# Attention of layers 0, 1 and 3: three score banks, one output bank, other places in the step

## What was changed

The scores go through banks 0, 1 and 5 in turn, and head 15 uses bank 1. The scores of a head wait for the maximum of the head that used its bank last, two to four heads earlier. All weighted sums go to bank 4, whose first sum of a half waits for the copy of the half before. In each step PE issues the transposes ahead of the scores. POOL's splits stand at steps 4, 6, 7, 8, 10, 12, 13 and 14 where they stood at every even step, and its copies of the values at 9 and 11 where they stood at 11 and 13. DVE's copies of the output stand one step later; of the final steps the output transposes follow one step later, and the normalization, its transposes and the projection two.

```diff
+        SBANKS = [(0, 1, 5)[k % 3] for k in range(NH - 1)] + [1]
+        SBACK = [min(d for d in range(1, NH) if SBANKS[(k - d) % NH] == SBANKS[k]) for k in range(NH)]
...
         def scores_pe(pe, layer, b, k, r):
-            reached(pe, s.sm, b, NH, k - 1)
+            reached(pe, s.sm, b, NH, k - SBACK[k] + 1)
...
-                mm = pe.matmul(psum[:, k % 2, qt * SEQ:qt * SEQ + n], ...
+                mm = pe.matmul(psum[:, SBANKS[k], qt * SEQ:qt * SEQ + n], ...
...
             if g % 2 == 0:
-                reached(pe, s.oc, b, 2, g // 2 - 1)
+                reached(pe, s.oc, b, 2, g // 2)
...
-                    mm = pe.matmul(psum[32 * j:32 * j + 32, 4 + g // 2, ...
+                    mm = pe.matmul(psum[32 * j:32 * j + 32, 4, ...
...
         PV_AT01 = T_LAG + QUAD
-        OCOPY_AT = (PV_AT01 + QUAD, PV_AT01 + 3 * QUAD - NH)
+        SPLIT_AT = (4, 6, 7, 8, 10, 12, 13, 14)
+        OCOPY_AT = (PV_AT01 + QUAD + 1, PV_AT01 + 3 * QUAD - NH + 1)
         OTRANS_AT = OCOPY_AT[1] + 1
-        YNORM_AT, YTRANS_AT, WO_AT = OTRANS_AT + 1, OTRANS_AT + 3, OTRANS_AT + 5
+        YNORM_AT, YTRANS_AT, WO_AT = OTRANS_AT + 2, OTRANS_AT + 4, OTRANS_AT + 6
...
-                scores_pe(pe, layer, b, k, r)
             if cur if k >= T_LAG else prev:
                 trans_pe(pe, layer, b, k - T_LAG)
+            if cur:
+                scores_pe(pe, layer, b, k, r)
...
-            if later and k % 2 == 0:
-                split_pool(pool, layer, b + 2, k // 2)
-            if nxt and k in (11, 13):
-                values_pool(pool, layer, b + 1, 1 - r, (k - 11) // 2)
+            if later and k in SPLIT_AT:
+                split_pool(pool, layer, b + 2, SPLIT_AT.index(k))
+            if nxt and k in (9, 11):
+                values_pool(pool, layer, b + 1, 1 - r, (k - 9) // 2)
```

More of the change, by code:

```diff
@@ L500, in scores_pe @@
                 n = keys_of(layer, qt)
-                mm = pe.matmul(psum[:, k % 2, qt * SEQ:qt * SEQ + n], q[:, qt * P:(qt + 1) * P], kk[:, 0:n],
+                mm = pe.matmul(psum[:, SBANKS[k], qt * SEQ:qt * SEQ + n], q[:, qt * P:(qt + 1) * P], kk[:, 0:n],
                                start=True, stop=True)
@@ L517, in max_dve @@
                 n = keys_of(layer, qt)
-                ins = dve.tensor_tensor_reduce(Srow[:, k % RS, qt, 0:n], psum[:, k % 2, qt * SEQ:qt * SEQ + n],
+                ins = dve.tensor_tensor_reduce(Srow[:, k % RS, qt, 0:n], psum[:, SBANKS[k], qt * SEQ:qt * SEQ + n],
                                                biasL[:, qt, 0:n], -1.0, 3.0e38, ALU.add, ALU.min,
@@ L617, in pv_pe @@
                     p0 = 2 * P if kt else 0
-                    mm = pe.matmul(psum[32 * j:32 * j + 32, 4 + g // 2, g % 2 * SEQ + q0:g % 2 * SEQ + SEQ],
+                    mm = pe.matmul(psum[32 * j:32 * j + 32, 4, g % 2 * SEQ + q0:g % 2 * SEQ + SEQ],
                                    Vpad[:, r, kt, k, :],
@@ L627, in ocopy_dve @@
             reached(dve, s.ot, b, 1, 0)
-            dve.tensor_copy(OTs[:, 2 * half:2 * half + 2, :], psum[:, 4 + half, :].rearrange("p (g t) -> p g t", g=2)
+            dve.tensor_copy(OTs[:, 2 * half:2 * half + 2, :], psum[:, 4, :].rearrange("p (g t) -> p g t", g=2)
                             ).then_inc(s.oc, 1)
```

## The program it belongs to

```python
q = queries.reshape(B, Sq, H, d).transpose(2, 0, 1, 3)      # H = 16, d = 16
scores = jnp.einsum('hbqd,hbkd->hbqk', q, k) / scale
weights = jax.nn.softmax(scores - NEG_BIAS * mask, axis=-1)  # layer 0
...
probs = jax.nn.softmax(jnp.where(mask, -jnp.inf, scores))    # layer 1, causal
out = jnp.einsum('bhst,bhtd->bhsd', probs, vh)
return out @ Wo.T + bo
...
attn = jnp.einsum('bhqd,bhkd->bhqk', q, k) + attn_bias       # layer 3, q and k normalized
x = x + jnp.tanh(g_xattn[i]) * attention(_layernorm(x), ctx_1024, ...)
```

## The kernel as it stood

| what | value |
|---|---|
| median of 3 runs | 2822.82 us (2822.25 to 2825.64) |
| the profiled execution, own time | 2825.72 us |
| its span | 2824.0 us |
| PE busy | 2366.6 us (84%) |
| DVE busy | 1095.2 us (39%) |
| ACT busy | 954.1 us (34%) |
| POOL busy | 647.5 us (23%) |
| granted clock of PE, mean | 0.919 |

### One profiled run, no edit

One profiled execution on the slowest core, in us unless ns is written; L12 is line 12 of the kernel. 1 busy time (PEld: TensorE's weight loads), 2 busy tenths in 40 slices (PEclk: granted clock), 3 DMA queues, 4 the chain that ended last, 5 costly groups with the idle time before them and its releaser, 6 DMA issues.

```text
span 2824.0 us, 39891 instructions
## 1 busy us (share of the span) xinstructions
PE 2366.6 (84%) x12748; PEld 1730.8 (61%) x12748; DVE 1095.2 (39%) x3421; ACT 954.1 (34%) x2221; POOL 647.5 (23%) x855
## 2 busy tenths in 40 slices
PE   3887587899999976998998799999996599629992
PEld 2564355557777754666665566688883266528882
DVE  5886467211111134455455521010005577502222
ACT  2774366111111113454544321222222277302220
POOL 2761484400000021000000040000005176040104
PEclk7998798899999988999999699999998799659996
DMA  7680674113444432000000210045542466035553
GB/s 140 113 175 17 101 122 78 55 44 114 157 166 166 171 108 69 1 1 2 0 0 1 79 67 32 0 153 195 195 156 67 61 109 99 0 125 192 199 187 123
DMA packets 134382, 271.30 MB, mean 96 GB/s; under 512 B 14096, under 2 KB 118588, under 8 KB 125696
## 3 DMA queue, kind: packets, MB, share of 16 engines
q1 hardware_dynamic: 115840, 117.65, 19.5%
q0 software_dynamic: 18432, 152.33, 14.5%
HBM read 214.04 MB, written 56.36 MB: 96 GB/s over the span
## 4 chain that ended last, share of the span: by engine, by line
PE 68%; POOL 7%; DVE 7%; DMA 7%; issue 6%; ACT 4%; SPq 0%; DVEq 0%; POOLq 0%; ACTq 0%
PE psum L1685 19%; PE psum L1696 12%; PE psum L1500 7%; PE psum L1514 6%; PE psum L1001 3%; PE psum L1046 2%; DMA parts<-HT 2%; PE psum L1113 2%; PE psum L1061 2%; DMA arena<-yrows,Srow 2%; PE psum L558 2%; POOL arena L1658 2%; PE psum L847 2%; PE psum L618 2%; PE psum L994 2%
## 5 line engine op out<-in xcount | busy, mean ns | idle before, releaser
L1685 PE MATMUL psum<-arena 128*128 128x256 f32 (+1 forms) x2400 | 540.6, 384 | 6.1 <-DMA arena<-in_f3r,Srow 4.3
L1685 PEld LDWEIGHTS psum<-arena 128*128 128x128 f32 (+1 forms) x2400 | 441.3, 188 | 96.2 <-issue 22.0
L1696 PE MATMUL psum<-arena 128*128 128x256 f32 x1504 | 348.2, 384 | 0.0
L1696 PEld LDWEIGHTS psum<-arena 128*128 128x128 f32 x1504 | 275.3, 190 | 54.5 <-issue 22.3
L518 DVE CUSTOM_DVE_ANT_0 Srow<-psum,biasL 128x256 f32<-128x256 f32 (+1 forms) x768 | 266.1, 397 | 108.2 <-PE psum L501 101.5
L1751 DVE TENSOR_TENSOR arena<-arena,psum 128x256 f32<-128x256 f32 x224 | 94.2, 421 | 504.2 <-ACT arena L1729 504.2
L571 ACT ACTIVATE PTb<-psum 128x512 f32<-128x512 f32 (+1 forms) x384 | 210.2, 558 | 118.6 <-PE psum L558 116.5
L558 PE MATMUL psum<-ident,Srow 128*128 128x128 f32 x1408 | 225.4, 280 | 25.2 <-POOL Srow L532 11.3
L1641 POOL COPY Srow<-Srow 128x1 uint32 (+1 forms) x64 | 11.9, 186 | 958.7 <-ACT arena L1710 503.2
L501 PE MATMUL psum<-arena 96*128 96x256 bf16 (+1 forms) x768 | 148.5, 277 | 96.1 <-DMA arena<-parts 66.6
L1729 ACT ACTIVATE arena<-psum 128x256 f32<-128x256 f32 x224 | 85.9, 383 | 365.9 <-PE psum L1685 365.8
(11 more groups left out here) (258 smaller groups left out, 3159.3 us busy)
## 6 DMA issues: line engine op xcount, KB each, us to landing
arena<-parts SPq DMA_DIRECT2D x288, 128.0 KB, 6.1
arena<-xrows SPq DMA_DIRECT2D x64, 256.0 KB, 2.8
yrows<-arena SPq DMA_DIRECT2D x64, 256.0 KB, 2.1
parts<-HT SPq DMA_DIRECT2D x32, 384.0 KB, 3.2
parts<-arena SPq DMA_DIRECT2D x16, 384.0 KB, 3.2
xrows<-arena SPq DMA_DIRECT2D x1, 5888.0 KB, 22.7
arena<-in_f2s SPq DMA_DIRECT2D x2, 2180.0 KB, 10.9
arena<-in_w SPq DMA_DIRECT2D x6, 512.0 KB, 3.7
```

The source lines that it names most:

```text
L1685: mm = pe.matmul(psum[0:w, bank + n % 2, 0:GT], wv[:, kc, k * P:k * P + w], XT[:, s, kc, :], start=(kc == 0), stop=(kc == DC - 1))
L1696: mm = pe.matmul(psum[:, 4 + s, t * D:(t + 1) * D], hidT[0:w, k, t * P:(t + 1) * P], d[0:w, k, :], start=(k == 0), stop=(k == nf - 1))
```

## A guess before measuring

No engine was taken as full; the engines lose the rest waiting for each other. Savings of 37 us (2.3 us for each of 16 batches) and 5 us in layer 3, plus 2 us cost, turn 2823 into 2783 us, range 2758 to 2808.

## Measured

Slower: a run takes 0.85% more time than it did.

The changed kernel takes 2842.91 us (median of 5 runs, 2841.83 to 2851.01) against 2822.25 us of the kernel before (median of 5, 2818.07 to 2825.64): a ratio of 1.0085, 95% interval 1.0066 to 1.0103. It is slower by 0.85%, outside the range of the prediction and on the other side.

The account below looks back on a forecast made before the run.

Parts of the forecast that it names:

- three waits: Attention loops: PE's scores for a bank, DVE's output copy for the weighted sums, POOL's first split for the previous batch's store.
- the cost of the moved steps: Ends of the attention loops: the extra steps there were put at 2 us in all.
- the credit of 27 us for the third bank: PE's scores waiting for a bank: half of 2.7 us a batch in layers 0 and 1; layer 3, 0.6 us a batch.
- its sentence on the slower side: Scores behind transposes needing POOL: backlog stalls PE 1 us in each of 24 batches, third bank gives nothing, 2847 us; slower 0.08.
- The credit for POOL's splits: Layers 0 and 1: splits starting at step 4 remove POOL's wait for the store; about 1 us a batch credited.
- The copy one step later: DVE's output copy, waiting 29.7 us, should find sums ready but then meet scores queued behind them; little counts twice.
- A count: Matmuls a batch in layers 0, 1 and 3: 168, 160 and 176, taking about 20.0, 19.4 and 20.2 us.

## Review

### Why the prediction was wrong

The change was forecast to save about 40 us (2783 us, range 2758 to 2808) by freeing three waits; it lost some 20 us (2842.91 against 2822.25 us, ratio 1.0085). The step that failed is the cost of the moved steps, put at 2 us; the credit of 27 us for the third bank failed with it.

**The main cause is where the change put PE's work in the loop: the projection, the order of scores and transposes, and the output transposes. It is shown by undoing each.** With the normalization and projection put back one step, the changed kernel took 2832.82 us (ratio to the kernel before 1.0031, so 0.54% less); with the scores put back ahead of the transposes, 2833.59 us (1.0040, 0.45% less); with both, 2819.33 us (0.9987, no longer slower). With the output transposes alone one step later it took 2830.52 us (1.0024, 0.61% less). Each difference carries some 0.3% either way, so the three can't be ranked, and they overlap (the output transposes are taken up with the copy, below).

- *The final steps.* The prediction costed the moved final steps at 2 us, for "the extra steps at the ends". It never placed them in the loop: the projection moved from step 11 to 13, where a weighted sum stands, and the addition to the residual to step 14, with the copy of the sums. In layer 3 the two jobs of PE take 2.8 us, DVE gets no scores for 2.91 us, then PE waits 1.39 us for DVE. Layer 3's scores took 180.3 us against 163.5 before; with the normalization and projection back one step, 166.8, and PE's waits for maxima there fell from 8.8 to 2.1 us. Part of it is the clock: after that wait the granted clock was 0.82 over 5 us, so in part at the half level, and the sixteen matmuls of a weighted sum took 1.94 us where they took 1.07. With the normalization and projection back the clock stayed at 1.00 in layer 3 from 2260 to 2430 us. An estimate of the shares: from 2265 to 2430 us the changed kernel's clock was below 1.00 in five stretches of 5 us (0.82, 0.83, 0.66, 0.99, 0.67), which lacks about 5 us of full-speed time at most; and PE's waits for other engines between the first and last scores of the layer fell from 23.6 to 17.4 us. That is some 11 of the 13.5 us.
- *The order in the step.* The prediction saw this only as a way for POOL's backlog to stop PE, in its sentence on the slower side (2847 us, near the measured time, but by another mechanism). The wait was for ACT: the transposes of a head need the exponential two heads earlier, ACT's exponential stands behind a subtraction that needs a maximum, and the maximum needs scores that now leave PE later in the step. In layer 0 (80 to 225 us), undoing the order took ACT's wait for maxima from 9.0 to 1.0 us, PE's wait for exponentials from 11.7 to 6.2 us, and the scores from 158.1 to 151.3 us. The Trainium skill, "PSUM — Partial Sum Buffer", section "Engine vs sequencer instructions", says that ScalarE's queue is a strict FIFO and that matmuls start in program order; the trace agrees, in that the order in PE's program alone moved those 5.5 us of waiting at the transposes.

**The credit for the third bank was wrong: 27 us expected, none measured.** The prediction took half of 43.3 us in layers 0 and 1 and 5 us in layer 3. The row of 43.3 us is of PE's weight load (PEld). PE's matmuls themselves waited 17.5 us there in the same stretch, 60 to 440 us; for the rest PE was still working on earlier ones.

```profile
PE psum L501 <- DVE nmax L518: 17.5, 38, 0.7
```

The Trainium skill, "TensorE: Matmul & The Clock Gate", section "Part 2: What happens when you issue a matmul", says that only weight loads are pulled ahead of running matmuls; the trace agrees, in that the weight load's wait is over twice the matmuls'. And even the matmuls' wait was not time: with the banks alone in the kernel before it fell from 27.6 to 14.4 us over the three layers, the transposes' waits for POOL and ACT rose by 13.7 us, and the time stayed (2821.80 against 2820.28 us, ratio 1.0002, interval 0.9987 to 1.0017).

**The credit for POOL's splits was right in its mechanism and near in size.** About 16 us were expected, for starting the splits later so that POOL no longer waits for the store and PE no longer for POOL. With POOL's new places alone the kernel before took 2810.51 us (ratio 0.9955, 0.45% or 12.7 us; 9.8 us between the medians), and PE's waits for POOL at the transposes went from 17.4 to 1.8 us. The place was off: layer 1 gave 7.7 us, layer 3, which was credited nothing for it, 2.5 us, and layer 0 only 1.1 us; why so little there is open.

**The copy one step later did what was said, but the other side of it was missed.** DVE's wait at the copy went from 40.6 to 0.4 us. The prediction said that DVE would then meet the scores behind the sums; it did not see that the output transposes still stand only one step behind the copy, which now comes after one maximum more. PE waits there 25.0 us, 3.7 us before. With the output transposes alone one step later the wait was 10.1 us and 0.61% came back. Part of this wait is of the order in the step: with the order undone it was 17.0 us. That it also explains why banks, splits and later copies together gave nothing (0.9987) where the splits alone gave 0.9955 is inferred from the difference of the two runs; the later copies weren't run by themselves.

**A count was off, without effect on the sum.** The prediction took 160 and 176 matmuls for a batch of layers 1 and 3; the trace has 164 and 180. By the counts in the stretches of 20 us that makes 19.9 and 20.7 us a batch, not 19.4 and 20.2, and the 168 of layer 0 make 19.8 us, not 20.0.

### What to carry to other kernels

Before moving steps in a software pipeline, write down for each step all jobs that land in it on each engine: two long jobs of the engine that feeds the others, put in one step, starve them by their sum. A wait counts as time only if nothing else waits when it is gone; try a buffer alone before crediting it, and read the matmuls' wait, not the weight load's. When a consumer is delayed to spare its own wait, look at who waits for the consumer.

### What the runs showed of the hardware that was not expected

The granted clock fell inside a running loop. In layer 3 of the changed kernel PE waited 0.43 us and then 1.39 us, between stretches of matmuls; after that the clock was at the half level, 1.2 GHz, for some 3 us (0.82 and 0.83 in the two stretches of 5 us from 2310 us), and back at 1.00 in the stretch from 2320 us. Two such waits stand in six batches of this layer, the second of 1.33 to 1.48 us. The clock fell after three of them (1.39, 1.39 and 1.45 us) and stayed at 1.00 after the others (1.33, 1.38 and 1.48 us), so the length of the wait alone didn't decide it. In the kernel before, where PE's waits in this loop were mostly below 0.7 us, the clock stayed at 1.00 in all stretches of layer 3 from 2265 to 2420 us; in its layer 1 it was at 0.50 from 340 to 345 us, after PE had waited 3.46 us for POOL. So a wait added to a full loop of matmuls can cost more than its own length, but need not.
